# A gated cross-attention and ternary feed-forward kernel: other places for the first batch's weight preparation, an earlier third x tile, and a loop written out

### Which function is being tuned?

```python
x = x + tanh(g_xattn) * attention(layernorm(x), ctx, Wq, Wk, Wv, Wo)   # softmax(q k / sqrt(128)) v, then Wo
n = layernorm(x)
h = silu(bit_linear(n, w_gate)) * bit_linear(n, w_up)
h = rms_norm(h, ln_weight)
x = x + tanh(g_ffn) * bit_linear(h, w_down)
# bit_linear(x, w): x rounded to 8 bits by its row's largest value, w rounded to -1, 0, 1 by its mean absolute value
```

### Which lines change?

The order of the weights' squares, maxima and splits in the first batch is another one; the first batch's preparation of the next context and x comes one or two steps later; the first k projection waits for k's split alone; the x tile 2 of the feed-forward is prepared in attention's last batch; the loop over the feed-forward's middle tiles is a Python loop, so that every tile has its own instructions.

```diff
-        SPLITS = (("k", 0), ("q", 0), ("v", 0), ("k", 1), ("q", 1), ("v", 1), ("o", 0), ("v", 2),
-                  ("k", 2), ("q", 2), ("o", 1), ("v", 3), ("k", 3), ("q", 3), ("o", 2), ("o", 3))
+        SPLITS = (("k", 0), ("q", 0), ("v", 0), ("k", 1), ("q", 1), ("o", 0), ("v", 1), ("v", 2),
+                  ("q", 2), ("k", 2), ("v", 3), ("o", 1), ("k", 3), ("q", 3), ("o", 2), ("o", 3))
...
@@ sync, step
-                if i == (9 if first(b) else 4) and not last(b):
+                if i == (10 if first(b) else 4) and not last(b):
                     turn(b + 1, 1)
...
-                if i == 13 and not last(b):
+                if i == (14 if first(b) else 13) and not last(b):
                     turn(b + 1, 0)
...
@@ gpsimd
             sh.round_x(nc, pool, 1)
+            sh.quant_x(nc, pool, 2)
+            pool.wait_ge(sh.xT_in[0], 16)
+            sh.round_x(nc, pool, 2)
...
@@ scalar
             squares("k", 0)
+            split_x(0)
             squares("q", 0)
-            split_x(0)
...
-                if i == 5:
-                    split_high("o", 0)
 
             def first_step_end(i):
-                if i == 6:
-                    split_high("k", 2)
-                    split_high("q", 2)
...
                 if i == 2:
                     split_high("q", 1)
+                    squares("o", 1)
                 if i == 3:
-                    squares("o", 1)
                     squares("o", 2)
+                if i == 4:
+                    split_high("o", 0)
                     split_high("v", 1)
-                if i == 4:
                     squares("k", 2)
...
+                if i == 6:
+                    split_high("q", 2)
+                    split_high("k", 2)
                 if i == 7:
-                    split_high("o", 1)
                     squares("q", 3)
                 if i == 8:
+                    split_high("v", 3)
                     squares("k", 3)
-                    split_high("v", 3)
+                    split_high("o", 1)
...
-                    if i == (8 if first(b) else 3):
+                    if i == (9 if first(b) else 3):
                         split_c(b + 1)
-                    if i == 11:
+                    if i == (12 if first(b) else 11):
                         split_x(b + 1)
...
@@ vector
-                if i == 5:
-                    scale(5)
 
             def first_step_low(i):
                 if i == 1:
                     split_low("v", 0)
+                if i == 7:
+                    split_low("k", 2)
+
+            def first_step_middle(i):          # called behind qk_low
                 if i == 2:
                     split_low("k", 1)
-                if i == 5:
-                    split_low("o", 0)
+                if i == 3:
+                    last_max("o")
+                if i == 4:
+                    scale(5)
...
-                if i == 3:
-                    last_max("o")
                 if i == 4:
+                    split_low("o", 0)
                     split_low("v", 1)
...
                 if i == 6:
-                    split_low("k", 2)
-                if i == 7:
                     split_low("q", 2)
-                    split_low("o", 1)
                 if i == 8:
                     split_low("v", 3)
+                    split_low("o", 1)
...
-                    if i == (8 if first(b) else 3):
+                    if i == (9 if first(b) else 3):
                         split_c_low(b + 1)
-                    if i == 8:
+                    if i == (10 if first(b) else 8):
                         x_stats(b + 1)
-                    if i == 10:
+                    if i == (12 if first(b) else 10):
                         norm_x(b + 1)
...
@@ vector, next_part (last batch)
+                if i == 11:
+                    dve.wait_ge(sh.xs_done["int"], 1)
+                    dve.wait_ge(sh.xs_done["dq"], 2)
+                    sh.x_stats(nc, dve, 2, xraw[:, 0, :], sh.x1_second, 16)
+                if i == 12:
+                    sh.x_scale(nc, dve, 2)
...
@@ tensor, first_step
-                pe.wait_ge(wlo_done, split_at("q", i // Q))
+                pe.wait_ge(wlo_done, split_at("k", 0) if i == 0 else max(split_at("k", i // Q), split_at("q", i // Q)))
                 if i == 0:
                     wait(pe, cT_in, TURN)
                     project(0, 0, 1, 0)
+                    pe.wait_ge(wlo_done, split_at("q", 0))
+                    wait(pe, xT_in, TURN)
                     project(0, 0, 0, 0).then_inc(qk_done, 1)
                 else:
...
-                    if i == 5:
-                        whole_bound("o")
...
                     project(0, i, 1, 0).then_inc(qk_done, 1)
+                if i == 4:
+                    whole_bound("o")
                 if i == 5:
                     output_head(0, 0)
...
@@ feed_forward
-            with e.Fori(4, TILES - 2, 2) as t:
+            for t in range(4, TILES - 2, 2):
                 step(t, 0)
                 step(t + 1, 1)
...
@@ feed_forward, gpsimd
-                if x1_ and not (isinstance(t, int) and t == 0):
+                if x1_ and t > 1:
                     round_x(t + 1, 1 - i)
-                if x2:
+                if x2 and t > 0:
                     quant_x(t + 2, i)
...
@@ feed_forward, vector, step
+                x2 = x2 and t > 0
```

More of the change, by code:

```diff
@@ L994, in step @@
                 qk_low(b, i)
+                if first(b):
+                    first_step_middle(i)
                 if live(b, i, 3):
@@ L1205, in step @@
             def step(b, i, par):
-                if i == 0:
+                if i == 0 and not first(b):
                     wait(pe, xT_in, TURN * (b + 1))
```

### What does the profiler show before the change?

How to read it: one execution, slowest core, us unless ns; L and a number is a source line. 1 busy time by engine, 2 the same in 40 slices (tenths; PEclk the granted TensorE clock), 3 DMA queues, 4 the chain that set the end, 5 groups by cost and what they waited for, 6 DMA issues and landing times. The chain is left out here.

```text
span 2109.2 us, 39078 instructions
## 1 busy us (share of the span) xinstructions
PE 2029.1 (96%) x13818; PEld 1357.0 (64%) x13850; DVE 1517.4 (72%) x3912; ACT 1012.0 (48%) x2292; POOL 338.6 (16%) x380
## 2 busy tenths in 40 slices
PE   4789999999999999999999999999999998999998
PEld 2556777777777777777777777777777773444443
DVE  5776766676666666677777777777766677888885
ACT  6643343434444444444434343434333336888886
POOL 0000000000000000000000000000000005888885
PEclk9899999999999999999999999999999999999999
DMA  9323343434344434354545464545443363444444
GB/s 300 96 74 66 91 91 91 91 93 89 92 91 93 90 92 91 91 111 111 114 107 119 103 121 101 120 102 121 81 101 73 91 153 70 108 108 111 110 112 93
DMA packets 520868, 219.34 MB, mean 104 GB/s; under 512 B 469888, under 2 KB 473984, under 8 KB 520576
## 3 DMA queue, kind: packets, MB, share of 16 engines
q1 hardware_dynamic: 520704, 217.17, 45.0%
HBM read 82.84 MB, written 23.07 MB: 50 GB/s over the span
## 5 line engine op out<-in xcount | busy, mean ns | idle before, releaser
L636 ACT ACTIVATE QK<-ps 128x512 f16<-128x512 f32 x256 | 152.8, 597 | 955.6 <-PE ps L1082 955.6
L1082 PE MATMUL ps<-xcT,w_k 128*128 128x256 f16 x3072 | 380.4, 274 | 9.4 <-DVE w_q L847 9.4
L1093 PE MATMUL ps<-w_v,xcT 128*128 128x512 f16 x1536 | 373.8, 381 | 12.4 <-DVE VO L815 10.0
L1134 PE MATMUL ps<-w_o,OT 128*128 128x512 f16 x1536 | 375.9, 381 | 6.9 <-DVE w_o L847 6.9
L1082 PE MATMUL ps<-xcT,w_q 128*128 128x256 f16 x3072 | 379.7, 274 | 2.0 <-DVE w_q L847 2.0
L1082 PEld LDWEIGHTS ps<-xcT,w_q 128*128 128x128 f16 x3072 | 301.8, 98 | 91.7 <-DVE w_q L847 2.5
L1082 PEld LDWEIGHTS ps<-xcT,w_k 128*128 128x128 f16 x3072 | 302.2, 98 | 46.0 <-DMA xcT<-xsplit 9.5
L914 DVE SCALAR_TENSOR_TENSOR QK<-ps,QK 128x512 f16<-128x512 f32 x256 | 176.7, 690 | 189.7 <-ACT QK L636 189.3
L644 ACT ACTIVATE Pf<-ps,nb_,bscl 128x256 f32<-128x256 f32 x512 | 283.0, 561 | 34.8 <-DVE nb_ L894 34.5
L1134 PEld LDWEIGHTS ps<-w_o,OT 128*128 128x128 f16 x1536 | 150.9, 98 | 187.4 <-issue 10.5
L919 DVE SCALAR_TENSOR_TENSOR OT<-ps,OT 128x256 f16<-128x256 f32 x256 | 108.7, 424 | 189.9 <-ACT OT L651 189.9
(11 more groups left out here) (145 smaller groups left out, 1887.7 us busy)
## 6 DMA issues: line engine op xcount, KB each, us to landing
area<-in_x_dram SPq DMA_DIRECT2D x32, 512.0 KB, 4.2
area<-in_ctx_dram SPq DMA_DIRECT2D x16, 512.0 KB, 3.9
PT<-Ps SPq DMA_TRANSPOSE x512, 2.5
x<-area SPq DMA_DIRECT2D x16, 512.0 KB, 3.0
VO<-in_L_ffn_w_gate_dram SPq DMA_DIRECT2D x32, 256.0 KB, 3.0
VO<-in_L_ffn_w_up_dram SPq DMA_DIRECT2D x32, 256.0 KB, 3.0
VO<-in_L_ffn_w_down_dram SPq DMA_DIRECT2D x32, 256.0 KB, 3.0
out_dram<-area SPq DMA_DIRECT2D x32, 256.0 KB, 2.4
```

Source lines behind the costliest of these rows:

```text
L1082: done = nc.tensor.matmul(QKp[i % 2][:, side * S:(side + 1) * S], w[:, i // Q, pw, kt, i % Q * P:(i % Q + 1) * P], xcT[:, par, side, pm, k ...
L1093: done = nc.tensor.matmul(bank[:, :], xcT[:, par, 1, pm, kt, t * P:(t + 1) * P], w_view["v"][:, group, pw, kt, :], start=(kt == 0 and (pm, ...
L1134: done = nc.tensor.matmul(Yp[t][:, :], OT[:, i % 2, po, t * P:(t + 1) * P], w_view["o"][:, i // Q, pw, i % Q, :], start=(i == 0 and (po, p ...
```

### What were the times without the change?

| | |
|---|---|
| time, median of 3 runs | 2114.21 us (2111.42 to 2114.7) |
| the profiled execution, its own time | 2110.97 us |
| its span | 2109.2 us |
| TensorE matmul busy | 2029.1 us, 96% |
| VectorE busy | 1517.4 us, 72% |
| ScalarE busy | 1012.0 us, 48% |
| GpSimd busy | 338.6 us, 16% |
| TensorE busy, 0 to 20, 20 to 40, 40 to 60, 60 to 80 us | 1.15, 11.21, 15.90, 10.18 us |
| TensorE busy, 1740 to 1760, 1760 to 1780 us | 16.43, 15.89 us |

### What was expected?

TensorE was taken to set the pace, losing time only where another engine hands over late; first batch 9, third x tile 4 and loop 3 us sum to 16 us, giving 2098 us, range 2088 to 2110.

### Faster or slower?

New time over old: 0.9951, so close to no change.

The changed kernel takes 2102.29 us (median of 5 runs, 2101.81 to 2102.93) against 2113.46 us before (5 runs, 2111.42 to 2114.7): 11.2 us less, ratio 0.9951 with a 95% interval of 0.9939 to 0.9962. The profiled execution spans 2100.0 us, 9.2 us less than before; TensorE is busy for 2027.5 us (2029.1 before).

A forecast was written before the change was run, and what follows sets the result against it.

The forecast's parts named there:

- its largest term: First batch of attention: 2 + 3 + 7 = 12 us gained, cut to 9 us for work that waits elsewhere.
- The forecast of 16 us in all: Whole kernel: first batch 9, third x tile 4 and loop 3 us, giving 2098 us.
- The second output split against the waits ahead of it: First batch, steps 7 to 8: the split's later place booked against the shrinking 4.56 us wait and its slow clock, gain 0.
- its unlikely case: Slower, 2121 us, chance 0.07: second output split holds TensorE 7 us, clock falls, waits move on, written-out loop fetches late.
- The first output split: First batch: the 6.95 us wait for output weights shrinks to 1 or 2 us; 5 us, plus 2 us for clock.
- The wait on the low half of QK: First batch: the 3.44 us wait goes, because the k split leaves the place ahead of it; 3 us booked.
- The start: Start of first batch: first k projection needs only k's split, so begins about one split earlier; 2 us booked.
- The first batch's total: First batch: 2 + 3 + 7 = 12 us, cut to 9 us for work that waits elsewhere.
- The change of place of the third quarters' splits of k and q: Later in the first batch: the third and fourth quarters' splits trade places; no gain of its own booked.
- The third x tile: Feed-forward: preparing it earlier removes TensorE's 4.00 us wait and the slow 24 matmuls behind it; 4 us booked.
- room in attention's last batch: Attention's last batch: the early x tile costs VectorE three microseconds in a batch with room.
- The loop: Feed-forward loop: 6 us of idle over 275 us; constants in place of registers shorten the ring delivering x; 3 us.

### Why the sum was near and its largest term was not

The main cause of the measured 11.2 us: the first batch's new order gave 5.3 us and the two feed-forward changes (the third x tile prepared in attention's last batch, and the middle tiles' loop written out) together another 5.3 us. The kernel with the first batch of before and both feed-forward changes shows it: 2107.61 us, between 2112.93 us for the kernel before beside it and 2102.29 us for the changed kernel. The first batch would have given about 16 us but for one split. With the second output split alone put back one step earlier, to the end of step 7, the kernel took 2091.75 us: 10.5 us less than the changed one and 15.9 us less than with the first batch of before.

The forecast of 16 us in all for a measured 11.2 is near partly by luck. In the first batch two of its terms gave nothing, and gains that it had not booked made up for them before the second output split took them away.

- **The second output split against the waits ahead of it, booked as zero: the step that failed.** The forecast set the loss from moving this split to the end of step 8 against the gain on the 4.56 us wait on value eviction (VectorE taking the value products out of TensorE's result memory). That wait did go, and the longest one on eviction is now 1.67 us. But the trade was not even: TensorE stood 8.40 us behind a chain of v split, squares of the last k quarter (with 1.07 us for its landing), output high part and output low part, which runs from 100.88 to 110.23 us, while TensorE reached the output product of the same step at 101.98 us. After the idle time the clock had fallen, to 0.69 in the ten microseconds from 110 us, and three groups took 2.9 us more than at full speed. TensorE's lead over the old kernel fell from 9.8 to 3.2 us there. Nor did the two have to be traded: with the split back in step 7 the wait on eviction is 1.77 us at most. The forecast had a price near it, a good 7 us and a fall of the clock, but only as its unlikely case.
- **The first output split, forecast 5 us and 2 for the clock: right.** Its 6.95 us wait became 2.88 us, and the matmuls behind it run at full speed (1.46 instead of 2.72 us). From the q projection before it, 0.7 us behind the old kernel, to the output product, 6.6 us ahead, TensorE gained 7.3 us. The part of the clock is not certain: of the four other profiles with this wait (2.88 to 3.02 us) three show a first group of 1.78 to 2.09 us. No run took this part away alone.
- **The wait on the low half of QK (the low float16 part of the projected q and k), forecast 3 us gained: moved.** It went from 3.44 to 1.13 us, but a new wait of 3.45 us stands at the second quarter of q, 6 us later, and TensorE reaches that q projection at 57.65 instead of 56.96 us: the term gave nothing.
- **The start, forecast 2 us: nothing that can be measured.** The first k projection came 3.8 us earlier, and TensorE's sum for the bound of the v weights then waited 5.00 instead of 0.81 us, for VectorE's maximum of a v quarter, which begins at 31.62 us (31.52 before) when that quarter has landed. With the start put back the kernel took 2103.2 us (2101.02 to 2104.81 us, which holds the changed kernel's 2102.29), and TensorE was level by 51 us.
- **The first batch's total, forecast 9 us after a cut: 5.3 us**, from parts that differed much more than the total did. The change of place of the third quarters' splits of k and q was named but not booked; TensorE's lead grew there from 6.6 to 9.8 us by step 8, with a 2.02 us wait for q's split in the old kernel gone.
- **The third x tile, forecast 4 us: 1.4 us.** That is what preparing this tile in the feed-forward again costs, 2103.65 against 2102.29 us, at runs that overlap. Counted from the feed-forward's first matmul, TensorE with the early tile was 4.3 us earlier right behind the place of the old 4.00 us wait and still 2.9 us at the last tile. But the forecast saw room in attention's last batch, and with the early tile TensorE left attention 1.2 us later (0.95 us in the two kernels with the first batch of before). The last 16 matmuls ran 1.2 us slower at a lower clock; this was so in each of the profiles with the early tile (5.93 to 6.31 us) and in neither of the two without (4.97, 5.13 us). Why the clock differs there was not tried.
- **The loop, forecast 3 us: 2.5 us.** With the hardware loop alone put back a tile took 10.70 instead of 10.58 us and TensorE waited 3.1 us for x tiles in 230 us. That register arithmetic in the waits is what lengthens the chain that delivers x was argued, not shown.

The first batch, the third x tile and the loop taken back one by one cost 5.3, 1.4 and 2.5 us, 9.2 in all; the two feed-forward parts together are worth 5.3 us but singly 3.9. They may cover for each other; with spreads of 1 to 4 us between the runs of one kernel it stays open.

The loop has a little left. In the changed kernel TensorE's matmuls show 1.3 us of idle in 230, but its weight loads still wait for the x tile once a tile (waits of all engines, 1820 to 2050 us):

```profile
PEld ps L1611 <- DMA xsplit<-xsplit: 12.1, 22, 0.6
```

The Trainium skill, in "Perfetto Trace Analysis", section "Identifying the Most-Contended Engine", says that matmul busy time misjudges how near TensorE is to its limit, because pipelined instructions look smaller in the trace. The trace agrees that it misjudges: idle between matmuls says 0.06 us a tile, while a tile takes 10.58 us against the 10.36 us of the first few tiles behind the 4.00 us wait in the kernel with the late third tile. Smaller instructions it does not show here: the 32 gate and up matmuls of a tile are 7.32 us in the changed kernel at 1781.90 us and 7.07 us in those first few tiles, so what a tile loses stands in its busy time.

### What carries over to other kernels?

When preparation is interleaved with the main work, ask of every moved piece in which step it ends and in which step it is first needed; if both are the same step, add up what the preparing engines do ahead of it, loads included, and price the wait with the clock behind it. A wait that is removed moves to the next late piece on the same chain: follow it to the first place that a DMA or another engine fixes in time before booking a gain. A gain at one stage's entry has to be followed through to the end of the kernel, and what the preparing engine delays in the stage before it must be taken off.

### What did the runs show of the hardware that was not expected?

Taking away a wait of 8.40 us gave 10.5 us: behind it TensorE ran at about half speed (2.76 against 1.47 us for 12 matmuls of 256 columns) for some 6 us, with a granted clock of 0.69 from 110 to 120 us. The Trainium skill, in "TensorE: Matmul & The Clock Gate", section "Part 1: The HAM clock gate (the "warmup" mystery)", has two states of TensorE's clock, 1.2 and 2.4 GHz; the trace's 2.76 against 1.47 us fits a change between the two.

At the kernel's end the same 16 matmuls, behind the same idle of 4.7 us, took 4.97 us in one kernel and 6.31 us in another, at granted clocks of 0.72 and 0.57 in that stretch. Behind the wait of 2.88 to 3.02 us for the first output split the first group of 6 matmuls ran at full speed in two profiles (1.46 us) and slower in three (1.78, 1.96 and 2.09 us).
